# Nineteen unread matmuls in the foreseen waits of TensorE's attention order

## The diff under test

When `attention_order` takes a ring use as the next work, all eight value tiles are done, the exponential that frees the next pair buffer is done by the model's times, and TensorE would wait, it puts one extra matmul into the list for each full 230 ns of that wait. Nineteen come out of it. Each multiplies a 96x128 block of the queries with 512 columns of keys into the pair buffer that the next real pair will overwrite. The model's own times are not altered by them, and the other engines skip them.

```diff
-RING_USE, PAIR, WEIGH, PROJECT, VALUES = "ring use", "pair", "weigh", "project", "values"
+RING_USE, PAIR, WEIGH, PROJECT, VALUES, WARM = "ring use", "pair", "weigh", "project", "values", "warm"
+WARM_NS = 230
...
         start, _, kind = min((max(pe, at), rank, kind) for rank, (at, kind) in enumerate((
             (at_use, RING_USE), (at_pair, PAIR), (at_weigh, WEIGH), (at_project, PROJECT), (at_values, VALUES))))
+        if kind == RING_USE and use and tile == NT and exp_done.get(m - 2, 0) <= pe:
+            order += [(WARM, m)] * int((start - pe) // WARM_NS)
         if kind == RING_USE:
...
+            def warm(m):
+
+                if m >= 2:
+                    pe.wait_ge(exp_ready, m - 1)
+                else:
+                    pe.wait_ge(vals_ready, 2 * NT)
+                nc.tensor.matmul(pair[m % 2][:, 0, :], q_stack[0:KROWS, 0, 0, 0, 0:P], k_stack[0:KROWS, 0, 0, 0, :],
+                                 start=True, stop=True)
+
...
                     values(n)
+                elif kind == WARM:
+                    warm(n)
                 else:
                     weigh(n)
```

## The computation

```python
x = x + spectral_attention(layernorm(x))          # FFT over each head, cumulative sum, inverse FFT
# second layer, with x = rmsnorm(layernorm(x)):
scores = einsum('bqhd,bkhd->bhqk', q, k) / sqrt(HD)
scores = where(causal, scores, finfo.min)
probs = softmax(scores)
attn = einsum('bhqk,bkhd->bqhd', probs, v) @ Wo.T
mod = 0.1 * tanh(attn @ A)
gate = silu(h @ W_in.T + mod * (h @ A) @ B)
out = residual + (gate * (h @ W_up.T)) @ W_down.T
```

## Where the time went without the edit

| | before |
|---|---|
| median of 3 runs | 289.72 us |
| lowest to highest | 289.25 to 291.88 us |
| profiled execution: its own time, its span | 289.9 us, 288.1 us |
| mean granted TensorE clock, share of full | 0.982 |
| TensorE matmul busy | 262.1 us (91%), 1594 instructions |
| VectorE busy | 191.9 us (67%) |
| ScalarE busy | 149.1 us (52%) |
| chain that ended last | TensorE 63%, VectorE 12%, issue 7%, ScalarE 5% |

### Its profile

How to read it: one execution, slowest core, us unless ns; L and a number is a source line. 1 busy time by engine, 2 the same in 40 slices (tenths; PEclk the granted TensorE clock), 3 DMA queues, 4 the chain that set the end, 5 groups by cost and what they waited for, 6 DMA issues and landing times.

```text
span 288.1 us, 4722 instructions
## 1 busy us (share of the span) xinstructions
PE 262.1 (91%) x1594; PEld 151.7 (53%) x1594; DVE 191.9 (67%) x641; ACT 149.1 (52%) x257; POOL 33.0 (11%) x31
## 2 busy tenths in 40 slices
PE   0898988958999969999999999999999999999996
PEld 0655755523644423344433443332576777778996
DVE  2167989755888897799889989792457455346111
ACT  2133564554465613665698399988735555343000
POOL 0873111333302600000000000000000000000000
PEclk9999999999999995899999999999999999999999
DMA  5950000079586704470000000000000000000111
GB/s 154 343 180 0 1 2 1 14 195 263 154 253 166 213 0 116 172 230 2 21 14 0 0 5 0 2 2 2 1 0 2 1 0 2 0 0 0 57 36 57
DMA packets 13008, 19.17 MB, mean 67 GB/s; under 512 B 1896, under 2 KB 10056, under 8 KB 12984
## 3 DMA queue, kind: packets, MB, share of 16 engines
q1 hardware_dynamic: 12984, 18.87, 22.4%
HBM read 14.37 MB, written 4.19 MB: 64 GB/s over the span
## 4 chain that ended last, share of the span: by engine, by line
PE 63%; DVE 12%; issue 7%; DMA 5%; ACT 5%; SPq 5%; POOL 2%; DVEq 0%; ACTq 0%; POOLq 0%
PE pair L805 12%; PE pv L751 10%; PE bank L719 10%; PE pair L734 9%; PE bank L851 8%; PE pair L659 2%; DMA region_e<-in_fwk_t 2%; PE pair L740 2%; PE pv L805 2%; DVE junk L1209 2%; SPq L481 2%; ACT region_a L989 1%; POOL region_e L1056 1%; PE pair L695 1%; DMA k_stack<-spread 1%
## 5 line engine op out<-in xcount | busy, mean ns | idle before, releaser
L1209 DVE CUSTOM_DVE_ANT_0 junk<-bank,cst 128x512 bf16<-128x512 f32 (+1 forms) x192 | 96.0, 554 | 14.0 <-PE bank L719 13.6
L989 ACT ACTIVATE region_a<-pair 128x1024 f32<-128x1024 f32 (+3 forms) x96 | 73.9, 810 | 32.2 <-PE pair L740 21.1
L719 PE MATMUL bank<-k_stack,q_stack 96*128 96x512 bf16 (+1 forms) x192 | 53.8, 344 | 2.9 <-DVE mpart L1209 1.5
L734 PE MATMUL pair<-q_stack,k_stack 99*128 99x512 bf16 (+3 forms) x192 | 51.3, 338 | 1.8 <-ACT region_a L989 1.3
L751 PE MATMUL pv<-region_a,vals 128*32 128x512 f32 (+3 forms) x384 | 41.1, 500 | 0.1
L719 PEld LDWEIGHTS bank<-k_stack,q_stack 96*128 96x128 bf16 x192 | 17.0, 99 | 40.8 <-DVE mpart L1209 28.1
L734 PEld LDWEIGHTS pair<-q_stack,k_stack 99*128 99x128 bf16 x192 | 17.9, 100 | 18.8 <-ACT region_a L989 9.0
L740 PE MATMUL pair<-later_b,ident_b 128*128 128x128 bf16 x128 | 25.1, 219 | 0.0
L851 PE MATMUL bank<-w_down_hi,hidden 128*128 128x256 f32 x128 | 22.9, 283 | 0.0
L1032 ACT ACTIVATE vals<-pair 128x512 f32<-128x512 f32 x16 | 9.5, 597 | 21.9 <-PE pair L815 21.9
L851 PEld LDWEIGHTS bank<-w_down_hi,hidden 128*128 128x128 f32 x128 | 19.6, 189 | 0.0
(11 more groups left out here) (141 smaller groups left out, 393.1 us busy)
## 6 DMA issues: line engine op xcount, KB each, us to landing
spread<-region_c SPq DMA_DIRECT2D x8, 384.0 KB, 3.5
q_stack<-spread SPq DMA_DIRECT2D x8, 192.0 KB, 3.3
k_stack<-spread SPq DMA_DIRECT2D x8, 192.0 KB, 3.4
x_t<-in_xt SPq DMA_DIRECT2D x2, 512.0 KB, 8.7
region_b<-in_x SPq DMA_DIRECT2D x2, 512.0 KB, 9.9
q_stack<-spread SPq DMA_DIRECT2D x8, 128.0 KB, 3.1
k_stack<-spread SPq DMA_DIRECT2D x8, 128.0 KB, 3.3
region_c<-in_wdown_t SPq DMA_DIRECT2D x2, 512.0 KB, 4.2
```

The lines of the kernel that those rows point to most:

```text
L719: nc.tensor.matmul(bank[use % RING][:, 0:keys], q_stack[0:KROWS, c, g, j, i % QT * P:(i % QT + 1) * P], k_stack[0:KROWS, g, k, j, 0:keys], ...
L734: last = nc.tensor.matmul(pair[m % 2][:, e, 0:BANK - q0], k_stack[0:KROWS + MROWS, g, b // QT, j, b % QT * P:(b % QT + 1) * P], q_stack[0: ...
L989: nc.scalar.activation(probs[:, m % PRING, :, 0:columns], pair[m % 2][:, :, 0:columns], ACT.Exp, scale=HD ** -0.5).then_inc(exp_ready, 1)
L1209: nc.vector.tensor_tensor_reduce(junk[:, use % RING, 0:keys], bank[use % RING][:, 0:keys], cst[:, mask:mask + keys], 1.0, LOWEST, ALU.add, ...
```

## Expected

VectorE's row maxima hold TensorE back first, then TensorE bounds the kernel. Gains of 1.7, 1.2 and 0.4 us (3.3 us), less 0.5 and 0.3 us, leave 2.5 us off 289.7 us: 287.2 us, range 285.4 to 289.7.

## On the chip

The kernel now needs 0.66% less time.

| | before | after |
|---|---|---|
| median of 20 executions each | 291.35 us | 288.21 us |
| lowest to highest | 289.18 to 292.20 us | 285.98 to 290.27 us |
| profiled execution: its own time, its span | 289.9 us, 288.1 us | 286.87 us, 285.1 us |
| mean granted clock of the profiled execution | 0.982 | 0.994 |

The ratio after to before is 0.9934 with a 95% interval of 0.9910 to 0.9958, by executions without the disturbed ones. By this ratio the change makes the kernel some 0.7% faster, 1.9 us of 291 us; the two medians lie 3.1 us apart. Executions of one and the same kernel spread over 3 to 4 us, so the size of the gain is known less well than its sign.

A forecast was written before the change was run, and what follows sets the result against it.

The forecast's parts named there:

- four pairs of score matmuls: From 111.4 to 118.5 us, two score matmuls cost 0.85 us against 0.43 us later; four such pairs make 1.7 us.
- about eight score chunks: In the stretch from 111.4 to 118.5 us, three chunks cost 1.17 us against 0.70 us; about eight make 1.2 us.
- 0.4 us for the rest: The weighing of values and the maxima's turn were to give back some 0.4 us.
- 0.5 us for VectorE and ScalarE: Taken off the 3.3 us gain at 111.4 to 118.5 us, because both engines then come closer to the limit.
- 0.3 us for misplaced matmuls: Taken off the 3.3 us gain for added matmuls that stand where the real machine has no gap.
- the added matmuls would cost little: Mostly at 102 to 111 us: about 4.2 us of work meant for gaps; late chunks cost little, VectorE having filled banks.
- TensorE stays the bound behind the stretch: After 111.4 to 118.5 us TensorE sets the pace, so the 2.5 us gain is carried to the end.
- the starting point: The whole kernel's time before the change, taken as 289.7 us, from which the 2.5 us gain was subtracted.
- the 1.00 as a sign of how little work keeps the clock up: At 58 to 65 us the granted clock was 1.00 although TensorE was busy only 3.82 of 7 us.

## Looking back

### Why the prediction was right in its mechanism and wrong in what it measured from

**The main cause.** The gain comes from TensorE's clock in the attention. Before, TensorE waited for VectorE's row maxima in gaps of 0.22 to 1.46 us between 102 and 108 us, and then ran at half its clock, at a granted 0.50 (1.2 of 2.4 GHz), until about 118 us, just where its own work set the pace. With the nineteen matmuls in those gaps the clock stays at 1.00 in the traces, and the stretch from 101 to 119 us became 2.64 us shorter. With their 512 columns cut to 16 and all else alike, the kernel took 291.9 us, a ratio of 1.0019 (0.9986 to 1.0052) to before, and the clock fell to 0.50 again. Of eight traces the four with the full nineteen have 1.00 from 108 to 116 us, the four without them or with the short ones have 0.50 to 0.53.

**The sum.** The prediction took 1.7 us for four pairs of score matmuls, 1.2 us for about eight score chunks and 0.4 us for the rest from the rows at either clock, less 0.5 us for VectorE and ScalarE and 0.3 us for misplaced matmuls: 2.5 us. Between the same two points of the two traces 2.64 us were gained. Its parts are (the turn is the four small matmuls that turn the maxima into rows):

| piece of the stretch | before us | after us |
|---|---|---|
| chunks and the wait for the maxima, up to the turn | 6.03 | 6.14 |
| the turn up to the first pair | 3.65 | 3.27 |
| four pairs up to the weighing | 5.89 | 3.41 |
| the weighing up to the next pair | 1.49 | 1.60 |

**The cost.** The prediction held that the added matmuls would cost little, because VectorE had filled banks to read. Nineteen of about 0.21 us are 4.1 us of work; seventeen stand in this stretch, and the first row of the table, where twelve of them are, grew by 0.11 us. The 0.3 us taken off for misplaced matmuls is thus more than what shows.

The 0.5 us taken off for VectorE and ScalarE was about right. The third row holds the four pairs and eight chunks, 2.9 us in the prediction's sum, and gave 2.48 us. Half of its 5.89 us would be 2.95 us (an estimate for twice the clock); it took 3.41 us, 0.46 us more. The stretch before and after (its length, then busy us and instructions of TensorE, its weight loads, VectorE, ScalarE and GpSimd, then granted clock, DMA share and GB/s):

```profile
111.38:117.27 5.89, 5.89 (x17) 2.23 (x15) 4.34 (x21) 3.08 (x3) 0.00 (x0) 0.50 0.81 231
110.73:114.14 3.41, 3.40 (x16) 1.32 (x17) 3.40 (x17) 2.77 (x3) 0.00 (x0) 1.00 0.68 193
```

VectorE is now busy for 3.40 of the 3.41 us, and ScalarE takes its four exponentials from 111.37 us on without a gap, where before it had gaps of 0.57 and 1.00 us. Behind it stands a new wait of 0.22 us for the next maxima, and the last row grew by 0.11 us.

**Carried to the end.** The prediction said that TensorE stays the bound behind the stretch, so the gain is kept. The lead was 3.02 us at 115.74 us and 3.0 us at the end.

**The step that failed: the starting point.** The prediction subtracted 2.5 us from 289.72 us, the median of three executions, and took the profiled one for the kernel, with one fall of the clock in it. Over 20 executions the median of before is 291.35 us, so this term of the sum was 1.6 us too small; with it the same 2.5 us give 288.9 us. The time came out at 288.21 us, 1.0 us above the forecast of 287.2 us, and the ratio was 0.9934 (0.9910 to 0.9958), a gain of 1.9 us if taken of 291 us, where 287.2 us would be a gain of 4.2 us on the median of 20. That the time still lies in the range of 285.4 to 289.7 us is partly luck: the range was drawn around the wrong base. The profiled execution of before, at 289.9 us, was one of the quicker ones. In other executions of either kernel TensorE runs at half its clock in other stretches too, and the nineteen do nothing for that:

- At 62 to 66 us, behind a wait of 2.5 us for ScalarE. The trace of before has 1.00 at 58 to 65 us, the first of the changed kernel 0.80, the second 1.00. The prediction used the 1.00 as a sign of how little work keeps the clock up; it was one outcome of a stretch that goes either way. Ten unread matmuls in that wait, without the nineteen, gave a ratio of 0.9949 (0.9914 to 0.9985).
- In the first projections, 12 to 17 us. The column of the granted clock reads 1.00 there in every trace, yet the same eight records take 3.70 us in one execution and 5.42 us in another. First the timeline and the stretch of the kernel before:

```profile
12.31 3.70 PE L603 MATMUL pair<-region_a,x_t 128*128 128x512 f32 x8 [0.68 <-ACT region_a L873]
```

```profile
12.00:16.00 4.00, 3.69 (x9) 1.78 (x10) 0.74 (x2) 1.08 (x3) 3.94 (x2) 1.00 1.12 335
```

Then those of the kernel with nineteen matmuls of 16 columns, in which nothing ahead of 80 us was edited:

```profile
12.03 5.42 PE L606 MATMUL pair<-region_a,x_t 128*128 128x512 f32 x8 [0.68 <-ACT region_a L887]
```

```profile
12.00:16.00 4.00, 3.97 (x5) 1.69 (x6) 0.00 (x0) 0.23 (x1) 3.94 (x2) 1.00 1.13 335
```

Here durations show the low clock that the column doesn't: nine records against five of the same sequence in the same 4 us.

**Why a stretch can go either way.** Two traces of the changed kernel have 0.80 and 1.00 at 58 to 65 us. The Trainium skill, "TensorE: Matmul & The Clock Gate", Part 1, says that the clock is low by default, that activity releases it, and that the chip's watch over it runs free of the kernel's start, so the same kernel may change its clock at different points from run to run. The two traces fit that, but no run here isolates it. In the attention of before no idle time of TensorE between 80 us and the fall at 107.6 us is above 1.46 us. The same page of the Trainium skill, section "A second HAM failure mode: psum-queue depth-cycling", says that short idle times between groups of matmuls that cycle through PSUM banks can bring the clock down. The trace of before agrees with that.

**What stays open.** The size over many executions is known less well than the mechanism. The medians with and without the nineteen lie 2.5 us apart when ten unread matmuls fill the wait at 58 to 61 us in both kernels, and 1.3 us when fourteen more stand in the first 8 us, with executions spread over some 2.4 to 4.5 us each; the two stretches compared above differ by 2.64 us. What took the rest in the second comparison is not shown.

All four traces with the full nineteen are of quicker executions, with a mean clock of 0.994 or more, so none shows what the slower ones do. The mean clocks of the changed kernel, 0.982 to 1.000 in 24 executions, overlap with those of before, 0.959 to 0.988 in 46: twelve of the 24 and seven of the 46 lie at 0.982 to 0.988. The mean clock still bounds how often the attention's fall can have come back. The trace of before, at 0.982, spends 10.2 us at half the clock, from 107.6 to 117.9 us, and the other three traces with the fall spend 10.2 to 13.7 us so. An execution at 0.988 spends about 6.9 us at half in all (an estimate: twice 0.012 of 288 us). So a fall as long as in these traces fits only executions at 0.982 or below, three of the 42 with the full nineteen. A shorter one is not excluded.

### What to carry to other kernels

Where TensorE waits in short gaps and then turns out slow, compare durations of the same matmul early and late; if the clock has fallen, unread matmuls in gaps that another engine sets can be worth far more than they cost (here 4.1 us of them lengthened the stretch with the gaps by 0.11 us, and 2.64 us were gained in all). What has to be in the gap is streamed columns, not instructions: with 16 columns instead of 512 nothing was gained. And a profile is one execution: where the clock can go either way in several stretches, take the median of many executions as the base, and do not read a rule out of a stretch that kept its clock once.

### What the runs showed of the hardware that was not expected

- The granted clock's column can read 1.00 while durations say that TensorE runs at half: at the start, eight projection records took 3.70 or 5.42 us under a column of 1.00. With fourteen unread matmuls ahead of them, from 1.35 us on, the sixteen records of the first weights took 2.02 us instead of 3.75, again both at 1.00. Before:

```profile
7.88 3.75 PE L564 MATMUL bank<-cst,region_a 128*128 128x128 f32 x16 [7.88 <-DVE region_a L1100]
```

and with the fourteen and no nineteen:

```profile
1.35 4.57 PE L667 MATMUL bank<-junk 128*128 128x512 bf16 x14 [1.35 <-POOL junk L1054]
7.44 2.02 PE L565 MATMUL bank<-cst,region_a 128*128 128x128 f32 x16 [1.51 <-DVE region_a L1111]
```

- Filling one weak stretch does not settle the next: with unread matmuls in the first 8 us and at 58 to 61 us, the granted clock was 0.76 at 43 to 50 us in one trace and 0.79 at 22 to 30 us in another, where the other seven traces have 1.00 in each case, and no execution of the twelve with the nineteen had a mean clock above 0.994.
